# Rotated tokens, twelve attention steps and a mixture of gated tokens in an eight-core hybrid layer

## The chip, the cores and the metric

One Trainium2 chip, 8 NeuronCores, one program on all of them. Each core has TensorE (PE; PEld are its weight loads), VectorE (DVE), ScalarE (ACT), GpSimd (POOL) and SyncE (SP), which issues most transfers. The metric is device time in microseconds of the slowest core; smaller is better. The engines run their own instruction streams in order and meet only at semaphores.

## The reference, cut to what matters

```python
# x: (2, 1024, 128).  Three layers, one after the other:
# 1. differential attention, causal, 8 heads of 2 maps (map width 8, value width 16)
q, k, v = x @ Wq.T, x @ Wk.T, x @ Wv.T
attn = softmax(q @ k.T * scale + causal)            # 16 maps of 1024 x 1024 per batch
o = (attn[map 0] - lam * attn[map 1]) @ v
x = x + rmsnorm_per_head(o) * (1 - LAMBDA_INIT) @ Wo.T     # x and xn: layernorm in front of each layer
# 2. mixture of 8 experts, top 1: gate = softmax(xn @ rw + rb), only the largest is kept
x = x + sum_e gate[e] * (xn @ expert_w[e] + expert_b[e])
# 3. causal linear attention (2 heads of 64, 128 features), FFN with 512 hidden, then the mixture again
x = ...
```

## The kernel before, in words

Four cores share a batch. A core owns 2 tiles of 128 tokens ("quarter"), and only for those it writes the output. But layer 3 needs the keys of all earlier tokens, so every core computes layers 1 and 2 for all 8 tiles of its batch. All cores compute the same 8 tiles; `pick_own` (L1339 to L1346, and the packing at L1389) then selects the own tiles into slots 6 and 7 by weights.

**Attention** runs in 8 steps, `STEPS = [(pair, half) ...]`: four pairs of heads over tiles 0 to 3 first, then the four pairs over tiles 4 to 7. One step has

- kind A, `score_group` (L894, mask products L901): queries against keys on PE, after which DVE takes the negated row maxima (`maximum`, L1286). 80 groups in all;
- kind T: POOL splits the maxima in three bf16 parts (`split`, L561 to L567), PE transposes them (L949), DVE stores them (L1296) and SP places them as extra rows of the query operand `Qop` (`place_maxima`, L460), so that the next product already has the maximum subtracted;
- kind B, `score_item` (L921): keys against queries on PE, ACT exponentiates (`exp_item`, L720, two instructions an item). 80 items in all, in three PSUM banks. For tiles 4 to 7 a product is 512 queries wide for key tiles 0 to 4, then 384, 256, 128;
- `mask` on POOL (L575) for diagonal rows, kind P, `outputs` (L941): values times exponentials, four fp32 column strips at once, one row of keys at a time, accumulated in bank 6;
- kind H, `head_products` (L958), then reciprocal, product, sum, square and root of the heads on DVE and POOL.

The order of the kinds is one string, `ISSUE`; PE, DVE, ACT and POOL all walk it. A, T, H and the like share a ring of two PSUM slots (banks 0/1 and 2/3). While the second half of the steps runs, the finished tiles 0 to 3 already go through output projection (D, W), normalisation (N), transposes (X), router (R) and gates (C).

**After the last H** comes `ffn_pe(0)` with `ffn_act` and `ffn_dve`: for each of 8 tiles two bias products (L1013) and two products of 512 columns with the expert weights (L1019), then 8 scaled copies on ACT (`weigh`, L801), one for each expert, a sum over the experts (L1456) and an addition (L1458) on DVE. Tiles 4 to 7 go in between through heads, projection, normalisation and router. Interleaved by tables (`T_P`, `KV_P`, ...) run the four key pairs and the query pair of layer 3: transposes, projections (L1060 to L1065), feature products (L1077, L1084), offsets (L1508 to L1514), exponentials (L775), features (L656) and state products (L1097). `BUSY_LATER`, `BUSY_P` and the like are matmuls with no result (`keep_busy`, L965), 34 of them in this stretch. At the end the own tiles go alone through the rest of layer 3 and the second mixture.

**Queues.** SP issues all key operands (24 transfers, L414), then T by T the maxima, and between the first three of these 12 transfers with query operands of the second half. POOL issues the query operands of the first half.

## Time and profile before

| | |
|---|---|
| device time, median of 3 runs | 229.47 us (229.31 to 230.19) |
| profiled execution, slowest core (core 0): span of its instructions | 227.1 us |
| what the metric has beyond that span | 2.4 us |
| spans of the 8 cores | 222.8 to 227.1 us |
| PE busy / DVE / ACT / POOL | 188.6 / 165.5 / 129.7 / 86.2 us |
| first score group, first exponential | 21.4 us, 37.7 us |
| last row maximum of the attention, last exponential | 123.6 us, 146.5 us |
| last head product (H) | 149.6 us |
| state of layer 3 complete | 198.7 us |

Busy shares are averages over stages with different limits. A busy PE is not a full PE: the spans of matmuls include their fill. So read the stages one by one: before the last maximum, up to the last exponential, up to the state, and the rest.

### The profile page before, as it was taken

To read this page: it belongs to the slowest core of one execution; us is meant where nothing else is said; L and a number is where in the kernel's file an instruction comes from. 1 tells how busy PE (TensorE), PEld (TensorE's weight loads), DVE (VectorE), ACT (ScalarE), POOL (GpSimd) and SP (SyncE) were. 2 spreads that over 40 slices of the span, in tenths; PEclk is the share of its full clock that TensorE was granted. 3 is DMA by queue.
4 is the path that set the end of the run, shared out by engine and by line. 5 is a ranking of instruction groups with operands and counts; after the bars stand their busy time and mean duration, and the time that the engine had idled before them with its cause. 6 is when DMAs were issued, how large, how long until landed. Compare 5 with 4: busy or idle time off the path is not lost.

```text
span 227.1 us, 4185 instructions; the slowest of 8 cores (222.8 to 227.1 us)
## 1 busy us (share of the span) xinstructions
PE 188.6 (83%) x1502; PEld 92.7 (41%) x1510; DVE 165.5 (73%) x327; ACT 129.7 (57%) x317; POOL 86.2 (38%) x198
## 2 busy tenths in 40 slices
PE   7673877776989889988999799898889989977880
PEld 7542323322334332232433233444355467864530
DVE  4786878985998999999998216267998993343366
ACT  5156003653667588799798888757419846512140
POOL 7789173813356621661631632641301222001100
PEclk9999558796999999999999999999999999999997
DMA  5739322011000000000000000000000000000000
GB/s 128 158 128 229 93 83 73 12 40 28 1 2 3 2 3 0 5 0 0 6 1 3 2 0 3 1 3 0 1 0 0 0 0 3 0 1 3 0 0 23
DMA packets 8340, 5.91 MB, mean 26 GB/s; under 512 B 2488, under 2 KB 7744, under 8 KB 8320
## 3 DMA queue, kind: packets, MB, share of 16 engines
q1 hardware_dynamic: 7120, 4.53, 7.7%
q0 software_dynamic: 672, 0.86, 1.5%
q10 hardware_dynamic: 528, 0.26, 0.5%
q8 instruction: 12, 0.20, 0.4%
q14 instruction: 8, 0.07, 0.1%
HBM read 2.27 MB, written 0.13 MB: 11 GB/s over the span
## 4 chain that ended last, share of the span: by engine, by line
PE 48%; DVE 30%; POOL 7%; issue 5%; ACT 4%; DMA 3%; POOLq 0%; DVEq 0%; ACTq 0%
DVE NP L1286 12%; PE ps L941 11%; DVE NM L1286 7%; PE ps L921 6%; PE ps L894 5%; PE ps L1019 5%; DVE arena L1456 3%; PE ps L965 3%; PE ps L958 3%; ACT E L720 2%; PE ps L1084 2%; DMA X<-x 2%; DMA Qop<-arena 2%; PE ps L844 2%; DVE st L1225 2%
## 5 line engine op out<-in xcount | busy, mean ns | idle before, releaser
L720 ACT ACTIVATE E<-ps 128x512 f32<-128x512 f32 (+2 forms) x160 | 80.0, 554 | 42.7 <-PE ps L921 40.6
L1286 DVE TENSOR_REDUCE NP<-ps 128x2 f32<-128x1024 f32 (+3 forms) x56 | 61.0, 1142 | 3.9 <-PE ps L894 2.8
L894 PE MATMUL ps<-Kop,Qop 64*128 64x512 bf16 (+3 forms) x192 | 32.5, 358 | 11.8 <-DMA Qop<-arena 3.5
L941 PE MATMUL ps<-E,Vu 128*32 128x512 f32 (+3 forms) x384 | 41.5, 511 | 0.1
L921 PE MATMUL ps<-Qop,Kop 64*128 64x512 bf16 (+3 forms) x192 | 29.8, 334 | 5.1 <-ACT E L720 4.2
L1286 DVE TENSOR_REDUCE NM<-ps 128x2 f32<-128x1024 f32 (+3 forms) x24 | 24.1, 1044 | 6.2 <-PE ps L901 6.1
L575 POOL TENSOR_SCALAR_AFFINE_SELECT E<-E 128x512 f32<-128x512 f32 x32 | 20.3, 638 | 21.1 <-ACT E L720 20.4
L801 ACT ACTIVATE arena<-ps,WG 128x128 f32<-128x128 f32 x72 | 19.8, 384 | 6.3 <-PE ps L1019 3.3
L894 PEld LDWEIGHTS ps<-Kop,Qop 64*128 64x128 bf16 x192 | 9.7, 96 | 27.7 <-DVE NP L1286 11.6
L502 POOL TENSOR_SCALAR ve<-mv 128x2 f32<-128x2 f32 (+1 forms) x10 | 2.0, 196 | 49.5 <-DVE mv L1228 49.4
L921 PEld LDWEIGHTS ps<-Qop,Kop 64*128 64x128 bf16 x192 | 8.3, 94 | 29.6 <-ACT E L720 27.0
L1019 PE MATMUL ps<-ew,arena 128*128 128x512 f32 x40 | 19.8, 616 | 0.0
L1456 DVE TENSOR_REDUCE arena<-arena 128x128 f32<-128x1024 f32 x10 | 19.0, 1900 | 0.6 <-ACT arena L801 0.4
L965 PE MATMUL ps<-Kop,identb 128*128 128x512 bf16 x58 | 18.0, 415 | 1.6 <-DVE NM L1286 1.3
L901 PEld LDWEIGHTS ps<-tri_keys,tri_rows 64*128 64x128 bf16 x256 | 12.6, 105 | 5.3 <-issue 2.0
L901 PE MATMUL ps<-tri_keys,tri_rows 64*128 64x64 bf16 x256 | 14.7, 205 | 0.0
L618 POOL TENSOR_TENSOR arena<-arena,half_c 128x8 f32<-128x8 f32 x8 | 13.2, 1653 | 3.5 <-DVE arena L1329 2.9
L561 POOL CAST M<-NM 128x16 bf16<-128x16 f32 x8 | 1.6, 198 | 29.8 <-DVE NM L1292 20.4
L941 PEld LDWEIGHTS ps<-E,Vu 128*32 128x32 f32 x384 | 8.0, 110 | 10.9 <-ACT E L720 5.0
L965 PEld LDWEIGHTS ps<-Kop,identb 128*128 128x128 bf16 x66 | 6.5, 100 | 12.2 <-issue 5.8
L1019 PEld LDWEIGHTS ps<-ew,arena 128*128 128x128 f32 x40 | 6.8, 189 | 8.2 <-issue 8.2
L1233 DVE TENSOR_SCALAR arena<-X,mv,rstd 128x128 f32<-128x128 f32 x26 | 7.4, 346 | 3.6 <-POOL rstd L503 3.6
(170 smaller groups left out, 260.8 us busy)
## 6 DMA issues: line engine op xcount, KB each, us to landing
Kop<-arena SPq DMA_DIRECT2D x12, 96.0 KB, 2.9
Qop<-arena POOLq DMA_DIRECT2D x6, 96.0 KB, 3.7
Qop<-arena SPq DMA_DIRECT2D x6, 96.0 KB, 2.3
w<-b_w SPq DMA_DIRECT2D x2, 256.0 KB, 3.7
ew<-f_ew SPq DMA_DIRECT2D x1, 512.0 KB, 7.4
...
```

The lines of the kernel that those rows point to most:

```text
L575: pool.affine_select(out=diag, in_=diag, compare_op=ALU.is_ge, fill=0.0, base=0, pattern=[[0, 2 * PAIR], [1, P]], channel_multiplier=-1).t ...
L618: pool.tensor_tensor(MI[:, k, :], MV[:, k, :], half_c[:, :], ALU.pow).then_inc(s_root, 1)
L720: act.activation(dst, src.rearrange("p (x q) -> p x q", x=len(heads)), ACT.Exp, scale=SCORE_SCALE).then_inc(s_exp, 1)
L801: last = act.activation(EO[:, n % RING, e, :], ps[:, b, e % EH * D:(e % EH + 1) * D], ACT.Copy, scale=WG[:, g, j, e:e + 1])
L894: last = pe.matmul(ps[:, first + h, j * width:(j + 1) * width], Qop[r, i // GT, PAIR * pair + x, i % GT * P:(i % GT + 1) * P], Kop[r, k0 / ...
L901: last = pe.matmul(ps[:, first + h, at:at + HALF], tri_rows[r, k, :], tri_keys[r, k, :], start=False, stop=k == 1)
L921: last = pe.matmul(ps[:, B_BANKS[(2 * m + h) % len(B_BANKS)], j * width:(j + 1) * width], Kop[r, kt // GT, PAIR * pair + x, kt % GT * P:(k ...
L941: last = pe.matmul(ps[col:col + 32, PV_BANK, W5 - width:W5], Vu[:, PAIR * STEPS[s][0] + x, kt, :], E[:, row % ESLOTS, 2 * x + h, W5 - widt ...
L965: pe.matmul(ps[:, bank, :], identb[:, :], Kop[:, 0, 0, :], start=True, stop=True)
L1019: pe.matmul(ps[:, first + b, :], FXT[:, t * P:(t + 1) * P], ew[:, b * EH:(b + 1) * EH, :].rearrange("p e d -> p (e d)"), start=False, stop ...
L1286: dve.tensor_reduce(to[:, :, heads[0]:heads[-1] + 1, i % GT], ps[:, first:first + 2, 0:len(heads) * (k1 - k0)].rearrange("p h (x w) -> p h ...
L1456: dve.tensor_reduce(ES[:, n % RING, :], eo.rearrange("p e d -> p d e"), AX.X, ALU.add).then_inc(f["sum"], 1)
```

## The change

**Tokens rotated.** The host gives each core its batch rolled by `later * P` tokens, so that its own tiles always are 6 and 7. Tokens that come after the own ones are now in front; their keys are masked for all queries by one more row of the operands: 4 small transfers put -1.6e38 into row 7 of `Kop` and ones into `Qop`. `pick_own` and its packing are gone.

**Twelve steps.** Four pairs over tiles 0 to 3, four over tiles 6 and 7, four over the middle tiles 4 and 5. Products B and P for tiles 4 to 7 are now at most 256 queries wide, both heads in one item. There are still 80 groups A and 80 items B.

**Groups.** The first group that goes through D, W, N, X, R, C during the attention has 6 tiles (0 to 3, 6, 7), the second has 2 (4, 5). In memory the slots are permuted: `SLOT = (2, 3, 4, 5, 0, 1, 6, 7)`.

**First mixture.** POOL makes 8 gated copies of a tile's tokens (`gate_tokens`: one multiplication with 128x1024 results), PE transposes them, ACT and DVE store one half each, and PE sums over the experts in PSUM: one bias product and 8 products of 128 columns. DVE adds the result. The second mixture is as before.

**Orders.** PE, DVE, ACT and POOL each get a string of their own. Filler matmuls of the stretch after the last H are down from 34 to 2; those in front of the first B from 13 to 8. The causal products (L1549) come ahead of the state. Query operands of the second half are issued from the ACT queue, right after the values are stored; SP places the first maxima behind all key operands, and no other transfers stand between the maxima.

```diff
-ISSUE = (
-    "AAAAAAAAATAAAA",
-    "BABABABABTBAAAPA",
...
-BUSY_LATER, BUSY_T, BUSY_LATER_X = 13, 3, 2
-BUSY_P = (4, 2, 5, 1, 0, 2, 2, 0)
+STEPS = [(0, 0, 4), (1, 0, 4), (2, 0, 4), (3, 0, 4),
+         (0, 6, 8), (1, 6, 8), (2, 6, 8), (3, 6, 8),
+         (0, 4, 6), (1, 4, 6), (2, 4, 6), (3, 4, 6)]
+SLOT = (2, 3, 4, 5, 0, 1, 6, 7)
+FIRST_TILES, LAST_TILES = (2, 8), (0, 2)
+MOE_TILES = (6, 7, 2, 3, 4, 5, 0, 1)
+LA_ORDER = (3, None, 1, 2, 0)
+PE_ORDER = (
+    "AAAAAAAAATAAAAATBABABABABAABBPBPABPPTAABHAABPABPBAPPBAHBABTPBAABPABPAPBHBTABBAABPPBAABPPABABAPBH",
+    "BTPAPABPABAPPBAPABPABHBABPTAPABBAPABPBAPPABABAPPBAPBTPBAPPABAPBPBAHBAPPBAPBTPABHBAPABPABABPBAPBA",
+    "PTBPAPAPABHBAPPBABTPABAPBDPBPAWPBBPABPPHBHPTBBPPBPXBPPBRBHBPPBPBPgPPzHeeyedewyeeyxterkeefyefeeyy",
+    "tgkeefyeeytkfssszqtakfqassss")
+DVE_ORDER = (
+    "AAAAAAAAATAAAAAATAAAAAAATAAHASAAAAHATAAAAHSTAAASAAAAAHTAAAAAAAHATAAAAAAASAATAAAASHAATSAHAAAAAASTA",
+    "AAHAASTAADAWAHHTSNXRHSSCgHeyLewyvenmueroyyeocvyemygueovymeyuovmuoaa")
...
+POOL_ORDER = (
+    "TTMMMTMMMHTMMMMMMHTMMHMMTMMHZTZZMMTZMHMHTHMMTZZZTHMMZMMWTHMMZHHZMMGZGHGwGvGGvGfGvffvffff",)
+EARLY_GROUPS = 8
...
 ROWS, ITEMS = [], []
-for s, (_, half) in enumerate(STEPS):
-    keys = STEP_TILES[half][-1] + 1
-    for kt in range(keys):
-        width = min(W5, P * (keys - kt))
+for s, (_, lo, hi) in enumerate(STEPS):
+    for kt in range(hi):
+        width = P * (hi - max(kt, lo))
...
+            for n in range(NG):
+                sp.wait_ge(s_clear[n], 2)
+                sp.dma_start(Kop[CLEAR_ROW:P:HALF, n, :, :].bitcast(fp32),
+                             pick_d[:, TB + n * (W5 // 2):TB + (n + 1) * (W5 // 2)].rearrange("o (h c) -> o h c", h=1
+                                                                       ).broadcast_to([2, HEADS, W5 // 2])).then_inc(s_keys, 16)
...
             for s in range(len(STEPS)):
                 place_maxima(s)
-                if s < PARTS:
-                    sp.wait_ge(s_cut[1][0], (2, 4, 5)[s])
-                    for later in range(2):
-                        load_operands(sp, 1, 0, s, later, s_ldq[1][later])
...
+            def gate_tokens(n):
+                t = MOE_TILES[n]
+                pool.wait_ge(ffn[0]["w"], 1 if t >= FIRST_TILES[0] else 2)
+                if n >= RING:
+                    pool.wait_ge(s_xd, 2 * (n - RING) + 2)
+                pool.tensor_tensor(GX[n % RING], FXN[:, t, :].rearrange("p (e d) -> p e d", e=1).broadcast_to([P, NE, D]),
+                                   WG[:, t, :].rearrange("p (e o) -> p e o", o=1).broadcast_to([P, NE, D]), ALU.mult
+                                   ).then_inc(s_gx, 1)
...
+            for later in range(2):
+                for part in range(PARTS):
+                    act.wait_ge(s_cut[1][0], (2, 4, 5)[part])
+                    load_operands(act, 1, 0, part, later, s_ldq[1][later])
...
+            def transpose_gated(m):
+                n, b = divmod(m, 2)
+                pe.wait_ge(s_gx, n + 1)
...
+                if n:
+                    pe.wait_ge((s_xa, s_xv)[b], n)
+                transposes(XD_BANKS[b], [GX[n % RING][:, e, :] for e in range(b * EH, (b + 1) * EH)], s_xd)
+            def sum_experts(n):
...
+                pe.matmul(to, WT[0:rows, g, :], EB[0:rows, t - GROUP_TILES[g][0], :], start=True, stop=False)
+                for b in range(2):
+                    pe.wait_ge((s_xa, s_xv)[b], n + 1)
+                    for e in range(b * EH, (b + 1) * EH):
+                        last = pe.matmul(to, XS[:, n % RING, e, :], ew[:, e, :], start=False, stop=e == NE - 1)
+                last.then_inc(s_y, 1)
...
-            def pick_own():
...
             state(0)
             state(1)
-            causal(0)
-            causal(1)
```

In the strings: `e` transposes half of a gated tile, `y` sums its experts, `d w x r` are heads, projection, transposes and router of the second group, `g` its gates' transposes, `t k f` transposes, projection and features of a pair of layer 3, `s` a state product, `q a` feature transposes and own scores, `z` one filler. For DVE `v m u o` are statistics, normalisation, values and offsets of a pair, `L` scales the last heads, `S` sums squares; for POOL `G` is `gate_tokens`, `Z` scales heads.

## Rows read from the trace of the kernel before

**Rows 1.** Busy time by stretch: us, then PE, PEld, DVE, ACT, POOL, granted clock, DMA.
```profile
21.85:37.30 15.45, 12.32 (x105) 5.25 (x108) 12.85 (x16) 0.00 (x0) 5.54 (x21) 0.56 0.36 90
37.30:52.80 15.50, 10.55 (x136) 4.37 (x133) 12.06 (x14) 8.53 (x18) 8.33 (x33) 0.89 0.14 38
52.80:123.60 70.80, 64.68 (x681) 23.57 (x682) 66.08 (x78) 54.54 (x110) 29.99 (x56) 0.98 0.01 4
123.60:146.50 22.90, 21.06 (x179) 8.45 (x175) 7.34 (x26) 19.55 (x40) 10.42 (x20) 1.00 0.01 2
149.70:185.15 35.45, 32.39 (x135) 17.06 (x136) 30.45 (x74) 21.97 (x78) 6.35 (x11) 1.00 0.00 1
185.15:198.73 13.58, 12.97 (x86) 10.88 (x86) 6.33 (x25) 7.54 (x25) 2.93 (x7) 1.00 0.00 1
198.73:227.10 28.37, 18.03 (x91) 11.11 (x93) 14.02 (x44) 5.83 (x17) 1.79 (x4) 0.94 0.02 5
```

**Rows 2.** Timeline, one item and one row of the second half: start, us, engine, line.
```profile
140.82 0.39 PE L921 MATMUL ps<-Qop,Kop 64*128 64x512 bf16 x2
141.14 1.06 PE L941 MATMUL ps<-E,Vu 128*32 128x512 f32 x8
141.31 1.08 ACT L720 ACTIVATE E<-ps 128x512 f32<-128x512 f32 x2 [0.23 <-PE ps L921]
```

**Rows 3.** Timeline, the start of the fifth step: what waited.
```profile
50.88 1.19 SPq L414 DMA_DIRECT2D Qop<-arena  x2
...
52.81 0.39 PE L894 MATMUL ps<-Kop,Qop 64*128 64x512 bf16 x2 [2.43 <-issue]
```

**Rows 4.** Groups by line, DVE work of a step's end: busy, mean ns.
```profile
L1311 DVE TENSOR_TENSOR arena<-ps,arena 128x256 f32<-128x256 f32 x8 | 3.4, 424 | 0.3
...
L1339 DVE TENSOR_TENSOR X<-ps,X 128x512 f32<-128x512 f32 x2 | 1.4, 692 | 9.0 <-PE ps L979 9.0
```

**Rows 5.** Timeline, a row of outputs at 256 columns.
```profile
62.85 0.64 PE L941 MATMUL ps<-E,Vu 128*32 128x256 f32 x8
```

**Rows 6.** Timeline, last exponentials and last head product.
```profile
144.58 1.87 ACT L720 ACTIVATE E<-ps 128x512 f32<-128x512 f32 x4 [0.16 <-PE ps L921]
...
149.55 1.00 PE L958 MATMUL ps<-pick,arena 128*128 128x68 f32 x8
```

**Rows 7.** Pieces of the chain that ended last: start, us, what.
```profile
153.91 0.53 PE ps L1013 x2
154.44 1.91 PE ps L1019 x4
156.35 0.45 PE ps L844 x4
...
210.55 1.96 PE ps L1208 x16
```

**Rows 8.** Timeline, filler matmuls after the last head product.
```profile
161.12 2.75 PE L965 MATMUL ps<-Kop,identb 128*128 128x512 bf16 x12
```

**Rows 9.** Groups by line, the sum over experts of one tile on DVE.
```profile
L1456 DVE TENSOR_REDUCE arena<-arena 128x128 f32<-128x1024 f32 x10 | 19.0, 1900 | 0.6 <-ACT arena L801 0.4
```

**Rows 10.** Groups by line, products of two SBUF operands on POOL.
```profile
L614 POOL TENSOR_TENSOR arena<-arena 128x128 f32<-128x128 f32 x7 | 2.8, 400 | 0.5
...
L563 POOL TENSOR_TENSOR MR<-NM,M 128x16 f32<-128x16 f32 x8 | 1.8, 219 | 0.7
```

**Rows 11.** Timeline, from the last tile's addition to the first own output.
```profile
184.86 0.29 DVE L1458 TENSOR_TENSOR X<-arena,X 128x128 f32<-128x128 f32 x1
...
198.75 0.36 DVE L1542 COPY ST<-ps 128x192 f32<-128x192 f32 x1 [2.78 <-PE ps L1097]
...
199.96 0.46 PE L1184 MATMUL ps<-VA,AM 128*128 128x96 f32 x2 [0.21 <-DVE AM L1549]
```

**Rows 12.** Timeline, two-operand work of DVE inside a POOL instruction.
```profile
147.52 1.65 POOL L618 TENSOR_TENSOR arena<-arena,half_c 128x8 f32<-128x8 f32 x1
...
148.07 0.16 DVE L1376 TENSOR_TENSOR LG<-LE,MX 128x32 f32<-128x32 f32 x1
```

1159 lines of the change are left out of this document (605 added, 554 removed).

## The prediction

> **What bounds the kernel now.** I first cut the span where the work changes its nature, by the busy time of each engine in each stretch [rows 1]; then I read the timeline at the cuts, and the chain that ended last for prices. The median of the runs shown is 229.47 us; the profiled execution has a span of 227.1 us, and 2.4 us lie around it. All sums below are made on that span, and the 2.4 us are kept.
>
> Up to the last row maximum (123.6 us) DVE sets the pace: it is busy 66.1 of 70.8 us from 52.8 us on, at 93%, while ACT has 77% [rows 1]. PE shows 91% too, but its spans contain the fill of every matmul, so I don't take it for the bound. In the two stretches before, DVE has 12.85 of 15.45 and 12.06 of 15.5 us; PE's granted clock there is 0.56 and 0.89. One stall stands out: the first group of the fifth step waits 2.43 us for nothing that the profile shows [rows 3]. In front of it SP issued the last query operands of the second half, at 50.88 us, because these stand in its queue behind the first three placements of maxima. So it is a transfer that comes late.
>
> From 123.6 to 146.5 us there are no maxima left and DVE idles (7.3 of 22.9 us). Now an item costs PE an in-order B and a P: the P starts 0.32 us after the B and runs about 1.0 us, and ACT, with 1.08 us of work for the item, waits 0.23 us [rows 2].
>
> The last exponential ends at 146.45 us, and the last head product starts at 149.55 us [rows 6]. From there to the state of layer 3 are 49 us, of which PE is busy 45.4 (two rows of [rows 1]); the rest, 28.4 us, is a chain on the own tiles.
>
> **The change part by part.**
>
> *Start.* The four mask transfers and one more for `before` delay SP's queue by about 1 us; the first group then waited for query operands from POOL, whose issue doesn't move. I take +0.3 us (0 to 1). The first B comes after 14 groups and T1, not 13: ACT starts some 1.6 us later, and has 23% to spare. The query operands of the second half leave ACT's queue from about 21 us on, when ACT has nothing else to do (busy 0.00 until 37.3 us) [rows 1]. That ends the stall: -2.1 us for DVE. Queued behind these issues on ACT is only the exponential of the lambdas, wanted at about 33 us; 12 issues at SP's 0.6 us (1.19 for two) are over by 29 us [rows 3].
>
> *Up to the last maximum.* All 80 groups stay. DVE gets more to do before the last of them: 4 more stores of maxima and 4 more minima at some 0.2 us (the small product of [rows 12] is 0.16): +1.5. Heads: five ends of steps of 0.42 us for the product and as much again for the small ones [rows 4] become four such and four of half the columns, about 0.7 us each: +1.8. D and W (copy, residual, statistics) of the first group, now 6 tiles, come ahead of the last maxima: 0.69 us for 512 columns [rows 4], so about 1.0 for 768, twice, and 1.9 for statistics: +3.9. Together +7. On the other side ACT and PE have room. So the last maximum ends at 123.6 + 0.3 - 2.1 + 7 = about 129 us, 5 us later.
>
> *The last items.* But now only 11 items B are left instead of some 18. An item's P is 256 columns: 0.64 us with its fill against 1.06 [rows 5, 2]. So B and P cost PE 0.32 + 0.57 = 0.9 us an item, below ACT's 1.08. With three more P than B, two X and R of 6 tiles, three H and a T in between, PE has 11 x 0.32 + 14 x 0.57 + 3.8 = 15.3 us, ACT 13.3. The last exponential ends at 129 + 15.4 = 144.4 us, 2 us earlier. After it come mask, P and store, without a bias and an expert product in front of H: H starts at 146.0, against 149.6, so -3.6 us. The pieces cost PE something, though: per pair of heads 12 rows of 256 and 2 of 128 columns in place of 5 of 512, one of 384, 256, 128. If only streaming counts this is nothing, since the columns are the same; with a fill of 0.21 us a row (1.06 less twice 0.42, as 0.64 less 0.42) it is 6 x 0.21 x 4 = 5 us of PE. While DVE leads with 93% I take nothing; the upper end stays for the range.
>
> *From the last H to the state.* Before, a tile costs PE 0.53 us for the biases and 1.91 for the experts [rows 7]: 19.5 us for 8, of which about 1.6 came ahead of H. After: two times 4 transposes at 0.45, and 9 fp32 products of 128 columns, which I price by the second layer's 8 such products in 1.96 us [rows 7]: 0.9 + 2.2 = 3.1 us, 24.8 for 8. That is +6.9 us of PE. Heads, projection, transposes and router of the second group are halved (-1.9), the gates' transposes add 0.2, and 34 fillers at 0.23 (12 in 2.75 us) [rows 8] become 2: -7.4. ACT gives 8 scaled copies for one copy, and DVE 1.9 us of sum for a copy of 0.69 [rows 9, 4]; they don't bound the stretch after.
>
> The last tile's addition came 35.45 us after H, at 185.15 [rows 1, 11], and PE was busy for 32.4 of these. Its work up to there changes by +6.9, -1.9, +0.2, and -5.5 for the 24 fillers that stood in this part: -0.3 us. The 3 us in which it idled I keep, as the new order has dependencies of the same kind. So the last addition comes after 35.1 us. From the last addition to the state it was 13.6 us [rows 11] of statistics, root, transposes, projections, features, offsets and exponentials of the last pair, one after the other; this chain is the same with the last two tiles now. So 48.7 us against 49.0; I put 49.5, since such a sum leaves small waits out.
>
> The rate of POOL is the unknown. `gate_tokens` makes 1024 results a partition from two operands. Rows exist for 128 (0.40 us) and 16 (0.22) [rows 10]: 1.6 ns an element gives 1.85 us, while eight times the whole instruction gives 3.2. I take 2.0. Following the new strings copy by copy, PE wants the third to fifth copies 1.5 us or more after they are made, behind root and reciprocal roots on the same engine; the seventh, for the last two tiles, waits for their gates and has no margin. So up to 2.4 us cost nearly nothing, and each 0.1 beyond costs 0.3 (third to fifth) plus 0.1 or 0.2. On this the Trainium skill (GPSIMD Engine Reference, Elementwise — side-by-side cycle accounting) says that GpSimd needs about 2.6 cycles an element for such a product; at the 1.2 GHz that it states this estimate is 2.2 us plus its fixed cost, so 2.4, and the sum would come out 0.2 us higher.
>
> *The end.* The causal products came after the state (first own output 1.2 us behind its start) [rows 11]; made in advance, they leave the copy of the state alone: -0.8 us. `pick_own` is gone, and is in the 35.1 us already.
>
> Sum: -3.6 + 0.5 - 0.8 = -3.9 us: 229.5 becomes 225.5 us.
>
> **The rivals.** About 0.5% (1.15 us) is what a measurement of this kernel can tell from no change.
>
> *More gain.* DVE's idle time before the last maximum (4.7 us from 52.8, 6.0 before) shrinks since groups and items are spread evenly to the end, and with no second group of four tiles to wait for the stretch after H comes near PE's own 43.7 us (45.4 + 6.9 - 1.9 + 0.2 - 7.4 + 0.5). Half of each is 5 and 2.5 us: 218 to 222 us. For it speaks that ACT and DVE are both under 93%; against it the chain of 13.6 us.
>
> *Nothing comes of it.* PE, not DVE, bounds the new order: fills of 5 us for shorter rows and 4 more T and H take back the 3.6 us. 229 us. For it: PE is at 91%, a mere 2% behind DVE.
>
> *Slower: the gated copies bound the stretch after H.* At 3.2 us a copy, eight are 26 us of POOL, with about 4 us of roots in between. PE then waits about 1.2 us three times for the third to fifth, and 2.5 us for the last two, some 6 us, and what is queued on ACT and DVE waits with it. 231.5 us. It decides from a copy of about 2.8 us on, where the gain is used up. Against it is the slope of [rows 10].
>
> *Slower: DVE and POOL get in each other's way.* If an instruction of DVE with two SBUF operands had to wait until POOL's copy is through, about six of the last heads' and offsets' products would each lose up to 1.5 us: +4, 229.5 to 233. In the trace such a product takes 0.16 us in the midst of a 1.65 us POOL instruction that reads SBUF too [rows 12], so I give it little. That it should wait is what the Trainium skill states (SBUF — State Buffer, Who interferes with whom): the second input of DVE and GpSimd's reads share one interface, held for a whole instruction. By that rule this case would come true; the row speaks against it.
>
> **How the numbers follow.** Forecast, 223 to 228.3 us: 0.40. More gain, under 223: 0.22. Nothing, 228.3 to 230.6: 0.15. Slower by the copies: 0.15; by the shared reads or a starved DVE, 0.08. Faster by over 0.5% are the first two, 0.62; within 0.5% 0.15; slower 0.23. For 8 in 10 I leave out the far half of "more gain" and of the slower ones: 219.5 to 232 us. The forecast's own range is 223 to 228.3.
>
> **What would show it.** The profile after should have no wait of 2 us at the first group of the fifth step; the last maximum at about 129, the last exponential at 144 to 145, the last head product at 146; an item at 1.1 us near the end. A gated copy on POOL of 1.9 to 2.4 us; half a tile's transposes at 0.45 and a sum at 2.2 us on PE, with PE the fullest engine after H; the state 49 to 50 us after H, and the first own output 0.5 us after the state. Wrong would be: copies over 2.8 us with PE's transposes waiting for POOL; PE above 95% with DVE under 90% before the last maximum; a granted clock below 1.0 after H, now that the fillers are gone; or a first group later than 22.5 us.

## The result, and the profile after

The changed kernel is slower: 249.44 us median (246.75 to 252.19) against 229.83 us (229.31 to 231.29) of the kernel before on the same chip, a ratio of 1.0805 (1.0703 to 1.0907). I had forecast 225.5 us and 219.5 to 232.0. The profiled execution took 246.75 us, with a span of 245.3 us on core 7.

On several chips one die ran at a lower clock; such runs and cores are left out of every number below, and where nothing was left to give a ratio from, the phases of the undisturbed cores stand in its place.

I cut the timeline of every core at the same events as in the prediction. A phase is the difference of two rows of one core; the table has the median of the eight cores, and what the prediction's sum implies for the phase, as a length or, with a sign, as a change. The end is the end of the last tile's addition in the second mixture; the output transfers' issue behind it takes some 2 us more in both.

| phase | before | after | predicted |
|---|---|---|---|
| start of the first score group | 19.9 us | 22.8 us | +0.3 |
| first group to end of the last row maximum | 101.0 | 114.3 | +4.9 |
| last maximum to last head product | 25.9 | 16.9 | 17.0 |
| last head product to last tile's addition | 35.3 | 44.0 | 35.1 |
| that addition to the state's copy | 13.9 | 16.7 | 14.4 |
| state to the end of the last addition | 26.3 | 25.6 | -0.8 |

So the third and the last row are as forecast, and four are not. The stretches of the changed kernel on core 7 (us, then PE, PEld, DVE, ACT, POOL, granted clock, DMA), from the first group on:

```profile
26.39:142.30 115.91, 101.30 (x1259) 45.47 (x1260) 98.35 (x139) 72.37 (x149) 57.05 (x146) 0.88 0.07 15
142.30:158.70 16.40, 14.06 (x182) 7.38 (x172) 7.95 (x32) 11.65 (x26) 10.75 (x22) 1.00 0.01 2
158.70:200.79 42.09, 36.46 (x269) 31.92 (x269) 26.36 (x74) 10.23 (x27) 19.83 (x21) 1.00 0.00 1
200.79:217.43 16.64, 13.13 (x77) 10.95 (x75) 5.86 (x20) 6.57 (x20) 3.33 (x8) 0.90 0.00 1
```

Read it against [rows 1]. From the first group to the last maximum DVE was busy 91.0 of 101.75 us, 89%, and is now busy 98.35 of 115.91, 85%; TensorE has 86% and 87%. Busy shares alone don't tell which of the two sets the pace. From the last head product to the last addition PE is busy 36.46 us, 4 us more than before, and idle 5.6 us, 2.6 more. In the next stretch the clock is 0.90 instead of 1.00.

The clock differs from core to core, and it has two levels, 1.2 and 2.4 GHz; a mean of 0.95 means a tenth of the stretch at the lower one. Before, every core had 1.00 from the last maximum to the state. After, six of eight have 0.90 up to the last head product, and seven have 0.92 to 0.96 from there to the last addition. So I compare phases, where I can, between cores of the same clock.

Two things stand out in the timeline. The first is at the start (core 6; start, us, what, from the chain that ended last):

```profile
1.61 3.49 POOL Kop L596 x2
6.66 5.51 DMA lamv<-a_lam
12.19 0.26 DVE lamw L1395 x2
17.91 4.22 DMA Qop<-arena
```

The mask transfers wait for POOL's clearing of `Kop` (until 5.1 us), and everything behind them on SP waits too. The lambda vectors, issued at 3.27 us before, are issued at 6.66 us and land at 12.17, and their product stands on DVE ahead of the cutting of all operands. On core 7 the keys end the wait instead; that the later weights land among them is the likely reason, and not shown:

```profile
18.93 6.69 DMA Kop<-arena
```

The second is after the last head product (core 7; start, us, engine, line):

```profile
157.06 1.90 POOL L739 TENSOR_TENSOR arena<-arena,WG 128x1024 f32<-128x1024 f32 x1
159.32 1.01 POOL L721 TENSOR_TENSOR MI<-MV,half_c 128x4 f32<-128x4 f32 x1
160.66 1.89 POOL L739 TENSOR_TENSOR arena<-arena,WG 128x1024 f32<-128x1024 f32 x1
163.63 1.90 POOL L739 TENSOR_TENSOR arena<-arena,WG 128x1024 f32<-128x1024 f32 x1
172.55 1.90 POOL L739 TENSOR_TENSOR arena<-arena,WG 128x1024 f32<-128x1024 f32 x1
```

```profile
157.36 0.28 DVE L1541 COPY WT<-ps 48x128 f32<-48x128 f32 x1 [0.38 <-PE ps L1114]
159.94 0.22 DVE L1472 TENSOR_TENSOR arena<-arena 128x64 f32<-128x64 f32 x1
160.71 1.87 DVE L1479 TENSOR_SCALAR MV<-MS 128x4 f32<-128x4 f32 x1
164.62 0.98 DVE L1484 TENSOR_TENSOR arena<-arena,MI 128x64 f32<-128x64 f32 x1
172.69 2.09 DVE L1380 TENSOR_SCALAR arena<-X,mv,rstd 128x128 f32<-128x128 f32 x2 [0.74 <-POOL rstd L601]
```

A gated copy takes 1.90 us, inside the 1.85 to 2.0 that I took. But a DVE instruction of four elements that starts inside one ends with it, at 162.58 against 162.55 us; the others end 0.1 to 0.3 us behind it. They are a product of two SBUF inputs (164.62) and scalings of one SBUF input (160.71 and 172.69). The copy from PSUM at 157.36 is not lengthened, and neither is the product of two SBUF inputs at 159.94, inside POOL's power of four elements (L721).

### The profile page after: what moved, and what is told of

It is laid out like the page before. It is cut to its first block, busy times and chain, and to the rows that moved or that the text cites. A ratio compares the mean times of both kernels' runs of the same rounds, so it can differ in the third digit from the quotient of the medians.

```text
span 245.3 us, 5147 instructions; the slowest of 8 cores (241.1 to 245.3 us)
## 1 busy us (share of the span) xinstructions
PE 196.3 (80%) x1927; PEld 117.1 (48%) x1927; DVE 166.3 (68%) x345; ACT 117.2 (48%) x265; POOL 111.9 (46%) x249
## 4 chain that ended last, share of the span: by engine, by line
PE 51%; DVE 21%; ACT 9%; SPq 5%; POOL 5%; issue 4%; DMA 3%; POOLq 0%; DVEq 0%; ACTq 0%
PE ps L1050 12%; PE ps L1029 9%; ACT E L837 7%; PE ps L1002 6%; DVE NM L1430 5%; PE ps L1069 3%; PE ps L1143 3%; DVE NP L1430 3%; DMA Kop<-arena 3%; PE ps L950 3%; DVE arena L1380 2%; SPq L489 2%; PE ps L1210 2%; DVE arena L1715 2%; PE ps L1076 1%
## 5 line engine op out<-in xcount | busy, mean ns | idle before, releaser
L837 ACT ACTIVATE E<-ps 128x512 f32<-128x512 f32 (+2 forms) x160 | 79.9, 553 | 42.9 <-PE ps L1029 41.0
L1050 PE MATMUL ps<-E,Vu 128*32 128x256 f32 (+3 forms) x576 | 44.5, 399 | 0.2 <-ACT arena L846 0.2
L1029 PE MATMUL ps<-Qop,Kop 64*128 64x256 bf16 (+3 forms) x288 | 31.0, 285 | 8.3 <-ACT E L837 8.1
L1430 DVE TENSOR_REDUCE NM<-ps 128x2 f32<-128x1024 f32 (+3 forms) x24 | 24.2, 1045 | 14.6 <-PE ps L1009 14.4
L1029 PEld LDWEIGHTS ps<-Qop,Kop 64*128 64x128 bf16 x288 | 9.7, 95 | 26.4 <-ACT E L837 18.8
L1050 PEld LDWEIGHTS ps<-E,Vu 128*32 128x32 f32 x576 | 13.1, 109 | 13.9 <-ACT E L837 5.3
L1143 PE MATMUL ps<-ew,arena 128*128 128x128 f32 x128 | 16.7, 282 | 1.5 <-DVE arena L1548 1.5
L1076 PE MATMUL ps<-Kop,identb 128*128 128x512 bf16 x29 | 10.2, 441 | 8.8 <-DMA Kop<-arena 8.3
L739 POOL TENSOR_TENSOR arena<-arena,WG 128x1024 f32<-128x1024 f32 x8 | 15.2, 1896 | 3.8 <-PE ps L950 3.6
L600 POOL TENSOR_SCALAR ve<-mv 128x2 f32<-128x2 f32 (+2 forms) x10 | 1.9, 194 | 32.1 <-DVE mv L1375 32.0
L1009 PEld LDWEIGHTS ps<-tri_keys,tri_rows 64*128 64x128 bf16 x256 | 13.5, 111 | 6.3 <-issue 3.8
L1143 PEld LDWEIGHTS ps<-ew,arena 128*128 128x128 f32 x128 | 15.0, 191 | 2.7 <-DVE arena L1548 1.7
L721 POOL TENSOR_TENSOR MI<-MV,half_c 128x4 f32<-128x4 f32 (+1 forms) x12 | 14.7, 1224 | 1.0
L950 PE MATMUL ps<-ident,arena 128*128 128x128 f32 x80 | 11.6, 279 | 3.6 <-DVE arena L1380 3.6
L866 ACT COPY arena<-ps 128x512 f32<-128x512 f32 x8 | 4.7, 588 | 15.4 <-PE ps L950 15.3
```

The costliest lines, as they stand in the source:

```text
L721: pool.tensor_tensor(MI[:, k, 0:n], MV[:, k, 0:n], half_c[:, 0:n], ALU.pow).then_inc(s_root, 1)
L739: pool.tensor_tensor(GX[n % RING], FXN[:, t, :].rearrange("p (e d) -> p e d", e=1).broadcast_to([P, NE, D]), WG[:, t, :].rearrange("p (e o ...
L837: act.activation(dst, src.rearrange("p (x q) -> p x q", x=len(heads)), ACT.Exp, scale=SCORE_SCALE).then_inc(s_exp, 1)
L950: last = pe.transpose(ps[:, bank, k * P:(k + 1) * P], src, ident[:, :])
L1009: last = pe.matmul(ps[:, first + h, at:at + HALF], tri_rows[r, k, :], tri_keys[r, k, :], start=False, stop=k == 1)
L1029: last = pe.matmul(ps[:, B_BANKS[(2 * m + h) % len(B_BANKS)], j * width:(j + 1) * width], Kop[r, kt // GT, PAIR * pair + x, kt % GT * P:(k ...
```

## The experiments

Kernels whose names begin with e are edits of the changed kernel, those with f of the kernel before. Ratios are to the kernel before on the same chip.

**The start.** First the query loads back to SP:

```diff
-            for later in range(2):                 # ScalarE's stream, behind the values
-                for part in range(PARTS):
-                    act.wait_ge(s_cut[1][0], (2, 4, 5)[part])
-                    load_operands(act, 1, 0, part, later, s_ldq[1][later])
...
             for s in range(len(STEPS)):
                 place_maxima(s)
+                if s < PARTS:
+                    sp.wait_ge(s_cut[1][0], (2, 4, 5)[s])
+                    for later in range(2):
+                        load_operands(sp, 1, 0, s, later, s_ldq[1][later])
```

> The changed kernel, but the 12 transfers with query operands of the second half are issued by SP between the first three placements of maxima, as before, and not by ACT behind the values. Theory (they compete with the key operands, whose landing took 4.5 to 4.9 us instead of 2.9 to 3.6, at 1.05 of DMA share from 20 to 30 us): the first score group comes at about 22 us instead of 26.4, the median ratio to the kernel before falls from 1.08 to about 1.06 (some 4.5 us, of which a stall of about 1 to 2 us at the first step over tiles 6 and 7 may take a part back). Rival (the four mask transfers and the one for before, in front of the keys on SP, or the X transfers in pieces, are what is late): the first group stays at 25 us or later and the ratio at 1.075 to 1.085.

Ratio 1.0775 (1.0706 to 1.0844), first group at 22.4 us. The 26.4 us in the expectation was core 7's; the median of the changed kernel was 22.8 already, so only 0.4 us went. ScalarE's queue is not what delays the start. Then the masks:

```diff
             for i, w in enumerate((wqT_d, wkT_d, wvT_d, woT_d)):
                 sp.dma_start(wT[:, i, :], w).then_inc(s_w, 16)
-            for n in range(NG):
-                sp.wait_ge(s_clear[n], 2)
...
-            sp.dma_start(before[:, :], pick_d[:, 0:TB].broadcast_to([P, TB])).then_inc(s_w2, 16)
...
             sp.dma_start(ebf[:, :], eb_d).then_inc(s_ebl, 16)
+            for n in range(NG):
+                sp.wait_ge(s_clear[n], 2)
...
+            sp.dma_start(before[:, :], pick_d[:, 0:TB].broadcast_to([P, TB])).then_inc(s_w2, 16)
```

> The changed kernel, but SP issues the four mask transfers and the one for before behind all loads of weights, directly in front of the key operands, instead of behind the first four weights. Theory (the masks wait for the clearing of the operands until 5.1 us; behind them the transfer of the lambda vectors lands at 12.2 us, and VectorE has its product ahead of the cutting of the operands; the 1.6 MB of later weights land among the operands): the lambda vectors land before 8 us, the first score group comes at 19.5 to 21.5 us on most cores instead of 21.3 to 26.4, and the ratio to the kernel before falls from 1.08 to 1.065 or less. Rival (the number of transfers on SP in front of the keys is what counts): the keys are issued at the same time, the first group stays at 22 us or later and the ratio at 1.075 or higher.

On the four undisturbed cores the first group comes at 19.8 to 20.5 us, and they end 4 to 7 us earlier than the changed kernel's median core. The order of SP's queue on core 3 shows why:

```profile
3.25 0.43 SPq L528 DMA_DIRECT2D lamv<-a_lam  x1
...
13.04 3.10 SPq L489 DMA_DIRECT2D Kop<-arena  x5
```

The keys are issued 0.4 to 0.9 us earlier than on the same cores of the changed kernel, no more, yet nearly all of the 2.9 us is back. So it was not the number of transfers on SP that cost, but the wait in front of the lambdas and the weights (which are 1.3 MB, less than I had written). The theory held, its rival fell.

**The gated copies.** Three edits of `gate_tokens`:

```diff
+                if n >= RING:                      # e2: six copies left out
+                    pool.memset(stand_in[:, n:n + 1], 0.0).then_inc(s_gx, 1)
+                    return
-                pool.tensor_tensor(GX[n % RING], FXN..., WG..., ALU.mult)
+                pool.tensor_copy(GX[n % RING], FXN...)                      # e3: one input, no gate
+                for e in range(NE):                                         # e4: eight pieces
+                    last = pool.tensor_scalar(GX[n % RING][:, e, :], FXN[:, t, :], WG[:, t, e:e + 1], None, ALU.mult)
```

> The changed kernel, but POOL makes only the first two gated copies; for the other six a tiny memset stands in, and TensorE transposes and sums the first two again and again: the gates and tokens of six tiles are left out of the first mixture. Theory (VectorE's instructions with a second SBUF operand or SBUF scalars wait for POOL's 1.9 us product, and what hangs on them): the scaling of the last heads and the normalisations of pairs go back to 0.2 to 0.3 us each, and the state comes 52 to 55 us after the last head product instead of 58.7; ratio 1.055 to 1.065. Rival (TensorE's own work of 9 fp32 products and 8 transposes a tile, with its dependencies and the lower clock of the end of that stretch, is what costs): 57 us or more remain, ratio 1.07 or higher.

Ratio 1.0531 (1.046 to 1.0602). The last addition comes 38.3 us after the last head product (44.0 in the changed kernel), the state 54.1 us after it. The theory held: 5.7 us go with the copies. But not all of that is the hold. This kernel has a clock of 1.00 in the stretch on all cores. So has core 7 of the changed kernel, and it needs 42.1 us; its cores with 0.92 need 44.5. At the same clock the copies cost 3.8 us. And 3 us over the 35.3 of before remain, at full clock.

> The changed kernel, but POOL's gated copy is a plain copy of the tile's tokens into all eight places, with one input and without the gates (all experts are added with weight 1). Theory A (it is POOL's second input that keeps VectorE's second input out): VectorE's scaling and normalisation inside such a copy take 0.2 to 0.4 us, and the state comes 55 us or less after the last head product. Theory B (any POOL instruction that works in SBUF keeps it out): they still take up to 1.9 us inside it, and 58 to 59 us remain. If the plain copy is also much shorter than 1.9 us, the measure is the length of VectorE's instructions that start inside one.

Ratio 1.048 (1.0394 to 1.0566), last addition 37.9 us after the head product. It looks like theory A, but the timeline says B (core 2, POOL, then DVE):

```profile
158.01 1.04 POOL L739 COPY arena<-arena 128x1024 f32<-128x1024 f32 x1
```

```profile
158.18 0.95 DVE L1471 TENSOR_TENSOR arena<-arena 128x64 f32<-128x64 f32 x1
159.16 0.23 DVE L1474 TENSOR_TENSOR arena<-arena 128x64 f32<-128x64 f32 x1
```

The two products are alike; the one that starts inside the plain copy ends with it. A one-input instruction of POOL holds DVE too, only half as long because it is itself half as long. What the hold costs is read from TensorE's idle time. The third row of the changed kernel's stretches above (core 7) runs from the last head product to the last addition at full clock; this is the same stretch of e3 (core 6):

```profile
150.59:188.55 37.96, 36.47 (x269) 31.94 (x269) 22.04 (x75) 10.24 (x27) 13.06 (x19) 1.00 0.01 1
```

TensorE is busy for 36.46 and 36.47 us; the 4.1 us between the two are its waits. In the changed kernel they are mainly waits for DVE, the second of them for a copy from PSUM that stands in DVE's order right behind the held scaling of 160.71:

```profile
PE ps L950 <- DVE arena L1380: 2.6, 2, 1.6
PE ps L1143 <- DVE arena L1548: 1.5, 1, 1.5
PE ps L1080 <- DVE arena L1484: 0.9, 1, 0.9
```

In e3 0.5 us is left of the second and 0.2 us of the third, and nothing of the first.

> The changed kernel, but each gated copy is eight POOL instructions with one expert's gate each (128x128, one input and a scalar per partition). By the nearest row such a piece takes 0.25 to 0.4 us, so 2.0 to 3.2 us a copy. Theory (the wait lasts as long as one POOL instruction): VectorE's instructions lose at most 0.4 us each, and if a copy stays under 2.4 us the state comes 55 to 57 us after the last head product. Rival (the rate of POOL is what costs, not its hold on VectorE): the longer copies make it 60 us or more, ratio 1.085 or higher.

Ratio 1.1049 (1.0972 to 1.1126), last addition 51.6 us after the head product. Groups of POOL (core 6), and DVE's normalisations (min, median, max ns):

```profile
L740 POOL TENSOR_SCALAR arena<-arena,WG 128x128 f32<-128x128 f32 x64 | 37.3, 605 | 0.1
```

```profile
L1380 DVE TENSOR_SCALAR arena<-X,mv,rstd x26: 325/340/571, 7.2 to 240.2; 128x128 f32<-128x128 f32 x26
```

My 0.25 to 0.4 us a piece was wrong: a piece takes 0.605 us, a tile 4.8 us. POOL's rate now bounds the stretch, as the rival had it. The longest normalisation is 0.57 us, against 1.84 in the changed kernel: the hold is as long as one POOL instruction.

ScalarE in POOL's place:

```diff
+            def gate_tokens(n):                    # ScalarE's stream
+                for e in range(NE):
+                    last = act.activation(GX[n % RING][:, e, :], FXN[:, t, :], ACT.Copy, scale=WG[:, t, e:e + 1])
-    OBBCBBOeed",
-    "extekfecetkeeftkffqtkqf")
+    OBBCBBOGGeGeGd",
+    "eGxteGkfeceGtGkeeftkffqtkqf")
```

> The changed kernel, but the gated copies are made by ScalarE, eight scaled copies of 128x128 a tile, and not by POOL; the second input of VectorE is then free. ScalarE was busy 1.4 to 4.2 us of every 10 after the last head product. Theory (POOL's hold on VectorE costs 4 to 6 us before the last addition): a gated tile takes 1.4 to 1.9 us on ScalarE, the last addition comes 38 to 40 us after the last head product instead of 42 to 44.6, the state 54 to 56 us after it; ratio 1.05 to 1.06. Rival (ScalarE, with its own half of the stores and the copies of layer 3 queued behind the gated copies, becomes what the rest waits for): 43 us or more, ratio 1.08 or higher.

Ratio 1.1201 (1.109 to 1.1312), last addition 54.6 us after the head product. A tile takes 2.44 us on ScalarE, not 1.4 to 1.9, and what stands behind it waits: TensorE waits 2.8 us for the heads' copy and 3.3 us for the scaled queries (core 4):

```profile
157.07 2.44 ACT L820 ACTIVATE arena<-arena,WG 128x128 f32<-128x128 f32 x8
```

The rival held. This remedy is worse than the lock.

**The fillers of the tail.** In the kernel before:

```diff
-BUSY_LATER, BUSY_T, BUSY_LATER_X = 13, 3, 2
-BUSY_P = (4, 2, 5, 1, 0, 2, 2, 0)
+BUSY_LATER, BUSY_T, BUSY_LATER_X = 0, 0, 0
+BUSY_P = (1, 0, 1, 0, 0, 0, 0, 0)
```

> The kernel before with 2 instead of 34 fillers between the last head product and the state. By my prediction's sum TensorE's work on the path falls by 7.4 us, so the state would come 42 to 44 us after the last head product instead of 49.2, ratio 0.975. Rival A (the fillers stood where TensorE waited anyway): 48.5 to 49.5 us, ratio 0.997 to 1.002. Rival B (without them the granted clock falls in this stretch): 50 us or more, with a clock below 1.0 in it, ratio above 1.003.

233.15 and 235.15 us against 229.1. The last addition comes 38.8 us after the last head product instead of 35.3. Stretches behind the head product and TensorE's wait, core 7:

```profile
159.00:169.00 10.00, 4.86 (x18) 3.14 (x18) 8.80 (x25) 3.17 (x11) 2.09 (x4) 0.83 0.00 1
169.00:179.00 10.00, 10.00 (x27) 5.00 (x28) 5.49 (x21) 4.65 (x18) 0.89 (x2) 0.66 0.00 0
```

```profile
PE ps L844 <- DVE arena L1233: 5.7, 2, 4.5
```

With the fillers that wait was 2.3 us. So most of them stood where TensorE waits for the normalised tokens anyway. After the wait the clock falls between its levels of 1.2 and 2.4 GHz (0.66 is a mean over both), and the products behind it run longer: L1019 took 680 ns on average instead of 617. Rival B held; my -5.5 us for this stretch was +3.5.

**What bounds the attention.** Less work for one engine:

```diff
+                if half_of(s) and 0 < kt < GT:     # e6: products 32 columns wide in 24 rows
+                    width = 32
+                if half and k1 == W5 and i % 2 and STEPS[s][0] < 3:          # e7: 12 maxima over 128 keys
+                    k1 = k0 + P
```

> The changed kernel, but for key tiles 1 to 3 of the eight steps over tiles 4 to 7 (24 rows) the products of values and exponentials are 32 columns wide instead of 256: most of their part of the sum is left out. That takes 24 times about 0.45 us, 11 us, from TensorE and nothing from VectorE and ScalarE. Theory (TensorE bounds the changed attention): from the first score group to the last head product 131 us become 125 or less; ratio 1.055 or lower. Rival (VectorE's maxima and its added work bound it, as I had it): they become 129 or more, ratio 1.07 or higher.

246.6 to 247.9 us; 129.7 us from first group to last head product, against 131.3. By the numbers of the expectation the rival held. But the clock of this kernel's cores was 0.866 to 0.920 over the span, against 0.914 to 0.932: with work taken from TensorE its clock was lower as well. So I compare cores of the same clock in that stretch, 0.95: 127.95 us here (core 5) and 128.75 in the changed kernel (core 2), with 6.5 us less of TensorE's work. Most of what was taken away did not come out of the time.

> The changed kernel, but 12 of VectorE's row maxima over 512 keys (tiles 5 and 7, first three pairs) look at 128 keys only: most keys of these rows are left out of the maximum. That takes about 10 us from VectorE. With 11 us taken from TensorE the stretch from the first score group to the last head product had become only about 1.7 us shorter. Theory A (VectorE's added work and pace bound the changed attention): it becomes 6 us or more shorter, from 131 to 125 or less. Theory B (no engine alone bounds it, the chain goes back and forth between TensorE, ScalarE and VectorE in a fixed order): it becomes 0 to 3 us shorter.

Ratio 1.0728 (1.0613 to 1.0843); 130.7 us. DVE has 9 us less, and that is worth 0.6; at the same clock of 0.95 it is worth nothing (128.77 us, core 7). DVE doesn't bound the changed attention, and theory B held.

> The kernel before with the same omission: for key tiles 1 to 3 of the four steps over tiles 4 to 7 (12 rows) the products are 32 columns wide instead of 512. It takes about 10 us from TensorE. Theory (VectorE bounded the kernel before up to its last maximum, TensorE the stretch behind it): only the rows behind the last maximum count, 1 to 3 us, ratio 0.985 to 0.995. Rival (TensorE bounded the kernel before throughout too): 4 us or more, ratio 0.98 or lower.

> The kernel before, but for tiles 4 to 7 the products of values and exponentials of key tiles 1 to 5 come in two instructions a strip (256 and 256 or 128 columns) in place of one (512 or 384): 20 rows more, nearly the form that they have in the changed kernel. Theory (each row more costs its fill of 0.2 us, up to 5 us of TensorE, and what of it lies ahead of the last maximum is partly hidden under VectorE): first group to last head product grows by 1 to 3 us, ratio 1.005 to 1.013. Rival (only columns count): ratio within 0.3% of 1. Second rival (all of the fill and more comes out): ratio 1.02 or higher.

Both edits used the wrong condition: in the kernel before, half 1 are tiles 0 to 3, so f1 narrowed the rows of these and f2 split four of them. On undisturbed cores 127.1 to 130.5 and 125.0 to 129.8 us, against 125.9 to 129.4: nothing follows but that these rows don't matter. With the condition mended:

> The kernel before, with the products of values and exponentials of key tiles 1 to 3 for tiles 4 to 7 (12 rows) 32 columns wide instead of 512; most of their part of the sum is left out. The earlier kernel of this kind took its rows, by a wrong condition, from the steps over tiles 0 to 3. It takes about 10 us from TensorE. Theory (VectorE bounded the kernel before up to the last maximum): from first group to last head product 127 us become 124 to 126. Rival (TensorE bounded it too): 122 or less.

> The kernel before, but for tiles 4 to 7 the products of values and exponentials of key tiles 1 to 5 come in two instructions a strip (256 and 256 or 128 columns) in place of one; 20 rows more, nearly their form in the changed kernel. The earlier kernel of this kind split, by a wrong condition, only four rows of tiles 0 to 3. If a row more costs its fill of 0.1 to 0.2 us, TensorE gets 2 to 4 us, and first group to last head product grows from 127 by 1 to 3 us, ratio 1.005 to 1.013. If only columns count, or VectorE hides it: ratio within 0.3% of 1.

f3 gave no usable time: even on the better die 130.7 to 136.8 us, at a clock of 0.89 to 0.94. Less work, and slower; by how much the clock and by how much the die is to blame stays open. f4 is clear: ratio 0.9994 (0.996 to 1.0028). Its groups on core 0, and those of the kernel before on core 4:

```profile
L945 PE MATMUL ps<-E,Vu 128*32 128x256 f32 (+3 forms) x544 | 40.8, 403 | 0.1
```

```profile
L941 PE MATMUL ps<-E,Vu 128*32 128x512 f32 (+3 forms) x384 | 40.7, 502 | 0.1
```

160 instructions more cost 0.1 us when the pieces follow each other. In the changed kernel the same line has 576 instructions and takes 42.9 us on core 2, and 44.2 to 45.3 on the others, whose clock is lower. The kernel before has 41.0 on its core 2, at about the same clock. So about 2 us are the form and the order of the rows, and the rest is clock. That it is the other products between the pieces fits, but no run separates it.

More work is the cleaner test:

```diff
-                if n < EARLY_GROUPS:
+                if n < EARLY_GROUPS or n >= 16:    # a filler ahead of each of 64 score groups
                     keep_busy(first, BUSY_EARLY)
```

> The changed kernel with one matmul without a result (512 columns, 0.2 to 0.4 us) ahead of each of the 64 score groups over tiles 4 to 7: some 14 us or more of TensorE's work, none of it needed by another engine. Theory (TensorE's instruction stream is on the chain nearly all the time in the changed attention): first group to last head product grows from 131 by 9 us or more. Rival (the chain is held by ScalarE and VectorE as much, TensorE has room): by 6 us or less.

> The kernel before with the same 64 matmuls ahead of its score groups over tiles 4 to 7. Theory (VectorE led the kernel before, TensorE had room up to the last maximum): first group to last head product grows from 127 by clearly less than in the changed kernel, 3 to 7 us. Rival (TensorE was as much on the path before as after, the difference of 4 us has another source): it grows by as much as in the changed kernel, 9 us or more.

First group to last head product: 148.1 us after (+16.8) and 140.1 before (+13.2). Six cores of about the same clock, from first group to last head product, show what became of the fillers: the kernel before (core 2), f5 (core 3), the changed kernel (core 2), e10 (core 4), and again e6 (core 5) and e7 (core 7):

```profile
21.62:147.70 126.08, 109.90 (x1130) 42.58 (x1130) 100.20 (x145) 84.44 (x178) 58.37 (x136) 0.96 0.08 21
21.15:160.76 139.61, 129.17 (x1194) 48.36 (x1194) 102.44 (x146) 85.04 (x180) 58.77 (x137) 0.96 0.07 19
24.48:153.23 128.75, 109.74 (x1427) 51.86 (x1430) 106.19 (x170) 84.02 (x174) 67.73 (x167) 0.95 0.07 16
21.69:167.48 145.79, 130.97 (x1494) 56.21 (x1494) 107.80 (x171) 85.62 (x184) 71.05 (x178) 0.96 0.08 19
22.05:150.00 127.95, 103.26 (x1431) 51.41 (x1430) 106.13 (x172) 86.10 (x191) 70.94 (x178) 0.95 0.10 22
20.47:149.24 128.77, 110.83 (x1431) 51.79 (x1430) 96.52 (x171) 85.46 (x186) 70.53 (x178) 0.95 0.09 22
```

64 fillers keep TensorE busy for 19 to 21 us. The kernel before takes up 6 us of these in TensorE's idle time and grows by 13.5; the changed one takes up 4 and grows by 17. So both the theory and the rival of f5 were half right: TensorE had some room before, but far less than I had thought, and it has less after. A filler stands behind the wait for its group's PSUM slot, so it can't use the idle time in front of that wait; that some of the growth is this place, and not TensorE's load, is not excluded.

The chain that ended last says the same. By line, from 52 us to the last maximum, the kernel before and the changed one, both on core 2:

```profile
by line: DVE NP L1286 38.4%; PE ps L941 18.1%; PE ps L921 11.3%; PE ps L894 9.1%; PE ps L958 4.6%; ACT E L720 4.2%; issue 3.9%; POOL arena L618 2.4%; POOL E L575 1.8%; PE ps L901 1.4%; POOL arena L610 1.3%; POOL arena L614 1.2%; DVE arena L
by line: PE ps L1050 26.1%; PE ps L1029 18.5%; ACT E L837 14.7%; PE ps L1002 11.3%; DVE NP L1430 8.4%; PE ps L1069 7.3%; issue 5.0%; ACT arena L846 1.9%; PE ps L1090 1.8%; PE ps L1009 1.2%; DVE NM L1430 1.1%; DVE arena L1458 1.0%; PE ps L10
```

Before, DVE's maxima and TensorE shared the chain; after, it runs through TensorE and ScalarE's exponentials, and DVE's maxima are 8% of it. In f5 too they are only 3% (core 3). But TensorE's load did not grow as the time did: on these two cores, at about the same clock, it is busy 109.9 and 109.7 us, and the stretch is 2.7 us longer because TensorE idles more, although the stall of 2.4 us is gone. (On core 0 of both, at 0.92 and 0.91, it is busy 2.1 us more and the stretch is 3.4 us longer.) The largest of these waits is for the exponentials (core 2, before and after):

```profile
PE ps L921 <- ACT E L720: 4.5, 11, 0.6
PE ps L1029 <- ACT E L837: 8.1, 22, 0.7
```

So about 3 of the median's +4.4 us stand at equal clock, and the other 1 to 2 go with the clock: it is 0.91 in this stretch on six of the changed kernel's cores, and 0.96 or more on four of the kernel before.

**What helps.**

```diff
-                if s < PARTS:                      # SP, between the first placements
-                    sp.wait_ge(s_cut[1][0], (2, 4, 5)[s])
-                    for later in range(2):
-                        load_operands(sp, 1, 0, s, later, s_ldq[1][later])
...
+            for later in range(2):                 # ScalarE, behind the values
+                for part in range(PARTS):
+                    act.wait_ge(s_cut[1][0], (2, 4, 5)[part])
+                    load_operands(act, 1, 0, part, later, s_ldq[1][later])
```

> The kernel before, but the 12 transfers with query operands of the second half are issued by ScalarE behind the values, as in the changed kernel, and SP only places the maxima behind the keys. By my prediction the stall of 2 to 2.4 us at the first group of the fifth step is gone and first group to last maximum becomes 2 us shorter, from 101 to 99, ratio 0.99. Rival (the operands then compete with the keys, or the stall is made up for later): ratio 0.997 or higher.

On undisturbed cores 98.5 us from first group to last maximum, against 101.0; its one fast run took 224.29 us, against 228.7 to 229.8. Of TensorE's waits from 40 to 60 us (core 0) the 2.4 us are gone:

```profile
PE ps L895 <- DVE NM L1287: 1.6, 4, 0.5
PE ps L895 <- DVE NP L1287: 0.5, 2, 0.3
PE ps L959 <- DVE NP L1287: 0.5, 1, 0.5
```

The last two runs put things together. The changed kernel with three remedies, the masks placed as in e5, and (`p`, `z` are fillers)

```diff
-                pool.tensor_tensor(GX[n % RING], FXN[:, t, :]...
+                for b in range(2):                 # each gated copy in two halves
+                    half = slice(b * EH, (b + 1) * EH)
+                    pool.tensor_tensor(GX[n % RING][:, half, :], FXN[:, t, :]...
...
-    "...PgPPzHeeyedewyeeyxterkeefyefeeyy" "tgkeefyeeytkfssszqtakfqassss"
+    "...PgPPzHeeppyedewppyeeppyxterkeeppfyefeeppyy" "tgkeeppfyeeppytkfssszzzzzqzzzztakzzfqassss"
```

> The changed kernel with three remedies, each in its own stretch or told apart by it: the masks and the transfer for before behind the weights; each gated copy in two halves of four experts, so that POOL holds VectorE for 0.95 us at a time and TensorE can start on the first half; 12 fillers ahead of the sums over the experts and 11 in the last pairs of layer 3, where TensorE waits. If the causes found so far are the ones that act here: first group at 19.8 instead of 22.8 us, last addition 38 to 40 us after the last head product instead of 44.0, state 14 to 15.7 us after that instead of 16.7; first group to last head product stays at 130 to 132 us. Together 7 to 10 us: ratio to the kernel before 1.035 to 1.05. If fillers and halves only move the waits: last addition 42 us or more after the head product, ratio 1.06 or higher.

243.91 us, against 230.6 and 231.7: about 1.055. On the undisturbed cores the first group comes at 19.2 to 21.2 us and the state 15.7 us behind the last addition, as expected. The last addition stays 42.0 to 45.2 us behind the head product: here the second theory held. Two halves follow each other without a gap (2.04 us for both), so DVE loses as much, once per half (core 5):

```profile
161.56 2.04 POOL L741 TENSOR_TENSOR arena<-arena,WG 128x512 f32<-128x512 f32 x2
```

```profile
161.70 1.98 DVE L1389 TENSOR_SCALAR arena<-X,mv,rstd 128x128 f32<-128x128 f32 x2 [0.45 <-POOL rstd L601]
```

And the kernel before with ScalarE's query loads and, on DVE, the first causal product ahead of the second half of the state:

> The kernel before with the two parts of the change that held what I predicted of them: query operands of the second half issued by ScalarE behind the values, and the first causal product ahead of the second half of the state on VectorE. From the phases (2.4 us less between first group and last maximum, 0.3 to 0.5 us less at the end) I expect 226 to 227 us against 229 to 229.5, ratio 0.985 to 0.991. Rival (the gain of the earlier look was chance among cores and runs): ratio 0.997 or higher.

Ratio 0.9721 (0.9546 to 0.9896), 222.92 to 226.1 us: faster than both kernels; whether by more than 2% the interval leaves open. Seven cores end between 219.6 and 221.9 us of span; 97.0 us pass from first group to last maximum. The gain is larger than I expected, and nearly all of it is the first edit's: from the state to the end only 0.2 us go. Part of it is clock, which is 1.00 from first group to last maximum on three cores here and on none of the kernel before.

## Why the prediction was wrong, step by step

**What bounds the kernel.** "DVE sets the pace" up to the last maximum, with "on the other side ACT and PE have room", was the first step that failed. In the kernel before it was half true: DVE's maxima were 38.4% of the chain, but of 19 us of fillers only 6 found room on TensorE. In the changed order it is false: 9 us less for DVE gain nothing at the same clock, and the chain runs through TensorE and ScalarE, for whose exponentials TensorE waits nearly twice as long. I had put the new order's waits at nothing. The rival "nothing comes of it: PE bounds" was nearer; but TensorE's load is not the whole of it either, as 6.5 us less of its work gained 0.8 us (e6), and it left out the losses at the start and behind the last head product, which are larger. Of my signs of being wrong two came: a first group later than 22.5 us, and a clock below 1.00 after the last head product.

**Start: +0.3 us.** Measured +2.9 at the median, +5.0 between the two profiled cores. I counted the five transfers as issue time and the queue behind them as harmless. I missed that the masks wait for POOL's clearing, what stands behind them on SP (lambdas, 1.3 MB of weights), and that DVE's lambda product is ahead of the operands. e5 gives nearly all of it back.

**Stall at the fifth step: -2.1 us.** Right in mechanism and size: -2.5 in f6.

**Up to the last maximum: DVE +7, sum +4.9.** DVE's added work was right: 98.35 against 91.0 us from first group to last maximum on the profiled cores, +7.35. But that isn't what the time hangs on (e7). Measured +13.3, of which 9 come back behind the last maximum, where fewer products are left. From first group to last head product it is +4.4: 1 to 2 us of clock, and about 3 that remain when 2.4 us of stall are gone and some 5 of other waits, and at most 2 of TensorE's work, have come. That these waits are the new order's is read from the rows; no run separates them. **The shorter rows: 0, upper end 5 us.** Measured about 2 us on this line at the same clock, and 0.1 us where the pieces follow each other (f4). The value lies between; a fill for each row more, as in the upper end, is not what they cost.

**The last items: 15.4 us, then 1.6.** Measured 15.1 and 1.8. That is partly luck: these are cores whose clock fell to 0.90, while the sum was made at full clock. Core 7, at full clock, needs 13.9 and 2.5.

**From the last H to the last addition: 35.1 us.** Measured 44.0. Three terms failed. The fillers: -5.5 taken. In the kernel before their loss makes the stretch 3.5 us longer (f7); in the changed one it shows as clock, 44.0 us at the median core against 42.1 at full clock, so 1.9 us. The mixture: 3.1 us a tile taken; a tile's transposes, gate product and sum follow each other at 3.27 us where nothing waits (from 195.02 to 198.29 us):

```profile
195.02 0.48 PE L1139 MATMUL ps<-EB,WT 16*128 16x128 f32 x2
195.43 2.05 PE L1143 MATMUL ps<-ew,arena 128*128 128x128 f32 x16
197.32 1.04 PE L950 MATMUL ps<-ident,arena 128*128 128x128 f32 x8
198.29 0.48 PE L1139 MATMUL ps<-EB,WT 16*128 16x128 f32 x2
```

that is 1.4 us more for eight. Over the stretch TensorE is busy for 36.5 us at full clock, where my sum has 32.1; what the other 3 us are stays open. TensorE idled less than I took (1.5 us in e3), so at full clock and with the hold halved the stretch is 38.0 us. And the shared reads, a rival to which I gave 0.08 together with another: with the copies left out or plain 5.7 to 6.1 us go (e2, e3), 3.8 to 4.1 of them at the same clock, and the rival had said +4. The copies' own length, 1.9 us, was right, and the longer estimate of 2.4 us beside it was not. I had argued from a DVE product of 0.16 us inside a POOL instruction of 1.65 us [rows 12]. That was a power of 8 elements, which doesn't hold DVE: in the changed kernel too the product at 159.94 us, inside such a power, takes 0.22 us. It was no stand-in for a product of 1024. The Trainium skill (SBUF — State Buffer, Who interferes with whom) says that DVE's second SBUF input and GpSimd's reads exclude each other for a whole instruction. The 0.98 us above (at 164.62) and e3's 0.95 us inside a plain copy, both products of two SBUF inputs, agree with it; the two rows of a power don't. The scaling of 1.87 us has one SBUF input, and was held as well.

**From that addition to the state: "this chain is the same".** Measured +2.8 us. It isn't the same, because of DVE's order (`yuovmuo`). Before, the statistics of the last pair follow the addition at 184.86 us [rows 11]; after, values and offsets of the pair ahead come first, which wait for TensorE and ScalarE:

```profile
200.79 0.29 DVE L1555 TENSOR_TENSOR X<-ps,X 128x128 f32<-128x128 f32 x1 [1.53 <-PE ps L1143]
202.68 0.42 DVE L1576 TENSOR_TENSOR VA<-ps,before 128x256 f32<-128x256 f32 x1 [1.59 <-PE ps L1186]
204.56 0.69 DVE L1588 TENSOR_REDUCE RM<-ps 128x4 f32<-128x512 f32 x1 [0.81 <-PE ps L1210]
205.56 0.48 DVE L1372 BATCH_NORM_STATS2 st<-X 128x6 f32<-128x128 f32 x2
```

The statistics start 4.8 us after the addition. The rest of it is the clock: at 1.00 the stretch takes 15.7 us (cores 5 and 6), at 0.90 16.7, at 0.74 19.4 (cores 1 and 4). With fillers there (e12) all cores have 1.00 and at most 15.7 us. That the order makes up the other 1.8 us is read from the rows; no run moved the statistics.

**The end: -0.8 us.** Measured -0.7, with the first own output 0.5 us behind the start of the state's copy, as forecast. In f8, which moves only the first causal product, it is -0.2.

Added up, +2.9 + 4.4 + 8.7 + 2.8 - 0.7 = 18.1 us, against 17.5 between the median ends of the cores. Of these, 1 to 2, 1.9 and 1.0 us in three phases are clock, some 4 to 5 in all. What stays open: why the clock falls more often in the changed attention; what the 3 us more of TensorE's work behind the last head product are; and what shorter waits for the exponentials would gain.
